# Second products of pairs 7 to 13 two steps behind their first products

## What was changed

Pair `j` has its second product in step `Y_STEP[j]`: `j + 2` for pairs 7 to 13, and `j + 1` for all others. So step 8 has no second product, and step 15 has two, of pairs 13 and 14. The work that a finished tile needs moves with it: `norm_at(s)` names the tiles whose statistics are taken in step `s`. None has its turn in step 9; tiles 4 to 10 are taken one step later than before; step 16 has two (10 and 11). In steps 9 to 14 the tile's turning stands behind the first product, and its int8 product behind the second one. Step 17 makes two int8 products. There is a third `a_t` buffer.

```diff
-        a_t = [sb(f"a_t{b}", [P, 2, D], f16) for b in range(2)]
+        a_t = [sb(f"a_t{b}", [P, 2, D], f16) for b in range(3)]
...
+        Y_LATE = range(7, 14)
+        Y_STEP = [j + 2 if j in Y_LATE else j + 1 for j in range(J - 1)]
+        def y_at(s):
+            return [j for j in range(J - 1) if Y_STEP[j] == s]
+        def residual_at(s):
+            return [j for j in range(J - 1) if Y_STEP[j] + 1 == s and j + 1 not in y_at(s - 1)]
+        def norm_at(s):
+            return [i for i in range(L - 1) if Y_STEP[i + E - 1] + 1 == s]
+        def scaled_late(s):
+            return s - 2 in y_at(s) and s - 1 not in y_at(s)
...
# sync (a_high, a_low and the second products read and write a_t[j % 3] likewise)
-                    after(sp, R["y"], s - 1)
-                    sp.dma_start_transpose(a_t[s % 2][:, :, :].rearrange("p two (k i) -> p (two k) i", i=P),
+                    after(sp, R["y"], s - 2)
+                    sp.dma_start_transpose(a_t[s % 3][:, :, :].rearrange("p two (k i) -> p (two k) i", i=P),
...
# gpsimd, loop over s
-                if BY_DVE_LAST <= s - 5 < T:
-                    biased(s - 5)
+                for i in norm_at(s):
+                    if i >= BY_DVE_LAST:
+                        biased(i)
...
-                if 0 <= s - 5 < T:
-                    x1_rstd(s - 5)
-                if 0 <= s - 7:
-                    summed(s - 7)
-                if 0 <= s - 5:
-                    rounded(s - 5)
-                if 0 <= s - 7:
-                    scatter(s - 7)
+                for i in norm_at(s):
+                    x1_rstd(i)
+                for i in norm_at(s - 2):
+                    summed(i)
+                for i in norm_at(s):
+                    rounded(i)
+                for i in norm_at(s - 2):
+                    scatter(i)
...
# scalar
-                if 0 <= s - 6 < T:
-                    x1_scaled(s - 6)
-                    quantized(s - 6)
+                tiles = norm_at(s - 1)
+                for i in tiles:
+                    x1_scaled(i)
+                if not scaled_late(s):
+                    for i in tiles[:1]:
+                        quantized(i)
...
-                if 0 <= s - 5 < T:
-                    x1_centre(s - 5)
-                if s < J:
-                    silu(s)
+                for i in norm_at(s):
+                    x1_centre(i)
+                silu(s)
+                for i in tiles if scaled_late(s) else tiles[1:]:
+                    quantized(i)
...
# tensor
-                if 0 <= s - 6 < T:
-                    turn_rounded(s - 6)
+                tiles = norm_at(s - 1)
+                if not scaled_late(s):
+                    for i in tiles[:1]:
+                        turn_rounded(i)
...
-                if s < J:
-                    first_product(s, e[s])
+                first_product(s, e[s])
+                for i in tiles if scaled_late(s) else tiles[1:]:
+                    turn_rounded(i)
...
-                if 0 <= s - 6 < T:
-                    int8_product(s - 6)
+                if not scaled_late(s) and len(y_at(s)) < 2:
+                    for i in tiles[:1]:
+                        int8_product(i)
...
-                if 0 < s < J - 1:
-                    second_product(s - 1, e[s - 1])
+                if s < J - 1:
+                    for j in y_at(s):
+                        second_product(j, e[j])
+                        if scaled_late(s) or j + 1 in y_at(s):
+                            for i in tiles[:1]:
+                                int8_product(i)
+                for i in tiles[1:]:
+                    int8_product(i)
...
# vector
-                if 0 <= s - 2 < J:
-                    first_residual(s - 2, tile[s - 2])
-                if 0 <= s - 5 < T:
-                    x1_stats(s - 5)
+                if norm_at(s) and len(y_at(s - 1)) == 2:
+                    x1_stats(norm_at(s)[0])
+                for j in residual_at(s):
+                    first_residual(j, tile[j])
+                    if j - E + 1 in norm_at(s):
+                        x1_stats(j - E + 1)
+                if scaled_late(s - 1):
+                    for i in norm_at(s - 2):
+                        second_scaled(i)
...
-                if 0 <= s - 5 < T:
-                    x1_amax(s - 5)
-                    x1_scale(s - 5)
+                for i in norm_at(s):
+                    x1_amax(i)
+                    x1_scale(i)
...
-                if 0 <= s - 6 < T:
-                    second_scaled(s - 6)
-                if s in A_DMA:
+                tiles = [] if scaled_late(s) else norm_at(s - 1)
+                if len(y_at(s)) == 2:
                     a_low(s)
+                    first_residual(y_at(s)[0], tile[y_at(s)[0]])
+                for i in tiles[:1]:
+                    second_scaled(i)
+                if s in A_DMA and len(y_at(s)) < 2:
+                    a_low(s)
+                for i in tiles[1:]:
+                    second_scaled(i)
```

More of the change, by code:

```diff
@@ L526, in a_high @@
                     act.wait_ge(R["aT"], pe_before(j) + 1)
-                    after(act, R["y"], j - 1)
-                    act.activation(a_t[b][:, 0, :], ps_h[:, b * D:(b + 1) * D], ACT.Copy).then_inc(R["ahi"], 1)
+                    after(act, R["y"], j - 2)
+                    act.activation(a_t[j % 3][:, 0, :], ps_h[:, b * D:(b + 1) * D], ACT.Copy).then_inc(R["ahi"], 1)
             def x1_centre(i):
@@ L724, in second_product @@
                 for k in ks:
-                    a_hi, a_lo = (a_t[b][:, part, k * P:(k + 1) * P] for part in range(2))
+                    a_hi, a_lo = (a_t[j % 3][:, part, k * P:(k + 1) * P] for part in range(2))
                     pe.matmul(ps_y, a_hi, w_at(e0, 0, k, 0, D), start=(k == 0), stop=False)
@@ L1112, in a_low @@
                     dve.wait_ge(R["ahi"], pe_before(j) + 1)
-                    dve.tensor_tensor(a_t[b][:, 1, :], ps_h[:, b * D:(b + 1) * D], a_t[b][:, 0, :], ALU.subtract)\
+                    dve.tensor_tensor(a_t[j % 3][:, 1, :], ps_h[:, b * D:(b + 1) * D], a_t[j % 3][:, 0, :], ALU.subtract)\
                        .then_inc(R["alo"], 1)
```

## What the kernel has to compute

```python
# x: 2048 tokens x 512, f32;  ctx: 4 experts, each one 512 x 512 matrix that serves as gate, up and down weight
xn = layernorm(x)
e = clip(token_id, 0, 24999) // 6250                 # one expert for each token
h = xn @ ctx[e].T                                    # "first product"
y = (silu(h) * h) @ ctx[e].T                         # "second product"
x = x + tanh(g_xattn) * y                            # "first residual", x1
# then on every token, with the FFN weight rounded to int8 by row
t = layernorm(x); s = max|t| / 127
x = x + tanh(g_ffn) * (round(t / s) @ w_int8.T * s * w_step + bias)   # "int8 product"
```

## The kernel as it stood

| | before |
|---|---|
| time, median of 3 | 165.74 us (164.99 to 168.13) |
| profiled execution | 165.86 us, its span 164.1 us |
| TensorE matmul (PE) busy | 148.7 us, 91% |
| VectorE (DVE) busy | 121.4 us, 74% |
| ScalarE (ACT) busy | 102.3 us, 62% |
| GpSimd (POOL) busy | 113.3 us, 69% |
| chain of waits, share of the span | PE 58%, DVE 18%, DMA 8%, issue 5%, ACT 4%, POOL 2% |
| `a_t<-a_nat`, 12 DMA transposes | median 3.1 us from issue to landing |

### One profiled run, no edit

The page is one execution under the profiler, slowest core; times in us unless marked ns, Lnnn a source line. Parts: engine busy times, 40 slices in busy tenths (PEclk is TensorE's granted clock), DMA queues, the critical chain, the costliest instruction groups (busy, mean ns, idle before and its releaser), DMA issues.

```text
span 164.1 us, 2963 instructions
## 1 busy us (share of the span) xinstructions
PE 148.7 (91%) x804; PEld 78.2 (48%) x804; DVE 121.4 (74%) x260; ACT 102.3 (62%) x205; POOL 113.3 (69%) x140
## 2 busy tenths in 40 slices
PE   6949979999998999999999999999999997999900
PEld 2439546555553555444444444444444443466400
DVE  4734958969586775888988988988768777699830
ACT  6945648968975499688788796654544453533400
POOL 6352475778857933359999999959559599588650
PEclk9975899999999999999999999999999999999995
DMA  4997529565697588345996969966862944806030
GB/s 169 299 321 218 212 64 311 155 192 181 177 365 229 131 225 287 64 79 93 119 137 116 162 84 130 161 105 114 120 83 48 129 78 54 128 0 130 2 154 38
DMA packets 31919, 24.05 MB, mean 147 GB/s; under 512 B 24352, under 2 KB 24352, under 8 KB 31904
## 3 DMA queue, kind: packets, MB, share of 16 engines
q1 hardware_dynamic: 28432, 15.47, 39.0%
q0 software_dynamic: 3328, 8.39, 26.4%
q10 hardware_dynamic: 144, 0.01, 0.0%
HBM read 9.71 MB, written 8.39 MB: 110 GB/s over the span
## 4 chain that ended last, share of the span: by engine, by line
PE 58%; DVE 18%; DMA 8%; issue 5%; ACT 4%; POOL 2%; DVEq 1%; SPq 1%; POOLq 0%; ACTq 0%
PE ps_ya L726 8%; PE ps_ya L728 8%; PE ps_ya L727 8%; PE ps_h L704 7%; PE ps_h L703 7%; PE ps_h L702 7%; PE ps_ya L769 6%; DMA ctx_sb<-in_ctx_dram 5%; DVE wt L951 3%; DMA a_t<-a_nat 3%; DVE sil L1102 2%; POOL out_dram L400 2%; PE ps_q L756 1%; ACT ffn_round L466 1%; DVE ffn_max L1142 1%
## 5 line engine op out<-in xcount | busy, mean ns | idle before, releaser
L726 PE MATMUL ps_ya<-wt,a_t 128*128 (+1 forms) x72 | 27.3, 380 | 1.9 <-DMA a_t<-a_nat 1.0
L702 PE MATMUL ps_h<-wt,x_t 128*128 (+1 forms) x76 | 28.8, 379 | 0.0
L703 PE MATMUL ps_h<-wt,x_t 128*128 (+1 forms) x76 | 28.8, 379 | 0.0
L704 PE MATMUL ps_h<-wt,x_t 128*128 (+1 forms) x76 | 28.8, 379 | 0.0
L727 PE MATMUL ps_ya<-wt,a_t 128*128 (+1 forms) x72 | 27.3, 379 | 0.0
L728 PE MATMUL ps_ya<-wt,a_t 128*128 (+1 forms) x72 | 27.3, 379 | 0.0
L396 POOL DMA_INDIRECT out_dram<-ctx_sb,row_of x12 | 22.2, 1849 | 2.3 <-issue 2.3
L1059 DVE SCALAR_TENSOR_TENSOR xg<-ps_ya,y_coef,xg 128x512 f32 (+1 forms) x18 | 13.5, 751 | 12.2 <-PE ps_ya L728 10.7
L335 POOL DMA_INDIRECT xg<-in_x_dram,row_of x16 | 16.1, 1006 | 6.1 <-issue 3.8
L344 POOL TENSOR_TENSOR rs<-ve,half 128x1 f32<-128x1 f32 x16 | 11.6, 727 | 11.2 <-DVE ve L962 7.3
L534 ACT ACTIVATE ctx_sb<-xg,mv 128x512 f32<-128x512 f32 x16 | 11.5, 721 | 11.1 <-DVE mv L1075 9.3
(11 more groups left out here) (177 smaller groups left out, 310.4 us busy)
## 6 DMA issues: line engine op xcount, KB each, us to landing
out_dram<-bias_row SPq DMA_DIRECT2D x4, 1024.0 KB, 4.8
ctx_sb<-in_ctx_dram SPq DMA_DIRECT2D x3, 1024.0 KB, 8.5
ctx_sb<-in_ctx_dram SPq DMA_DIRECT2D x2, 512.0 KB, 3.9
ffn_sb<-in_L_ffn_weight_dram SPq DMA_DIRECT2D x1, 1024.0 KB, 6.1
xg<-in_x_dram,row_of POOLq DMA_INDIRECT x16, 3.6
bias_in<-in_L_ffn_bias_dram SPq DMA_DIRECT2D x1, 256.0 KB, 7.5
out_dram<-ctx_sb,row_of POOLq DMA_INDIRECT x16, 5.8
a_t<-a_nat SPq DMA_TRANSPOSE x12, 3.1
```

The costliest lines, as they stand in the source:

```text
L702: pe.matmul(to, x_hi, hi, start=(k == 0), stop=False)
L703: pe.matmul(to, x_lo, hi, start=False, stop=False)
L704: mm = pe.matmul(to, x_hi, lo, start=False, stop=(k == K - 1))
L726: pe.matmul(ps_y, a_hi, w_at(e0, 0, k, 0, D), start=(k == 0), stop=False)
```

## Expected

TensorE was taken as the bound, busy for 76.00 of 76.00 us from 60 to 136 us. The sum was 165.7 + 1.8 (end) - 0.5 (transpose) = 167.0 us; the forecast was 166.9 us, range 165.0 to 168.6 us.

## Measured

Slower: a run takes 4.4% more time than it did.

The kernel became slower: 172.44 us, median of 10 executions (170.05 to 173.10), beside 165.45 us (162.81 to 168.13) before in the same runs. The ratio is 1.044, 95% interval 1.036 to 1.052.

A forecast was written before the change was run, and what follows sets the result against it.

The forecast's parts named there:

- the right side: Whole kernel: slightly slower, 166.9 us; chance 0.84 for within 2%, 0.13 for slower by over 2%.
- the longer queue on GpSimd: GpSimd's step 18: one more sum and scatter, 3.3 us, put the rounding of tile 14 some 2.6 us later.
- the later placement gains nothing: TensorE, 60 to 136 us: always busy, no transpose of pairs 7 to 13 waited for, so more slack removes nothing.
- The wait of 0.99 us for the transpose of pair 16: Before pair 16's second product: it stays in about half of the executions, worth 0.5 us less at best.
- Nothing else moved: Rest of the kernel: no further change in time beyond the 1.8 us at the end and 0.5 us for the transpose.
- The end takes up about 0.8 us: Last scatter, at 158.22 us: its 0.67 us of issue absorbs roughly 0.8 us of the delay; 1.8 us reach the end.
- its slower case: Step 16's two tiles delay transposes of pairs 16 and 17 by 1 us each, nothing absorbed: 169.5 us; over 2% slower, 0.13.

The follow-up runs named there:

- the kernel with both edits: The changed kernel with tile 11's scaling on VectorE moved behind the residual of pair 16 and GpSimd's scatter of tile 11 left out: 166.34 us, ratio 1.0035.

## Looking back

### Why the prediction was wrong

The prediction said 166.9 us, 1.2 us above the 165.7 us that it started from, with a range of 165.0 to 168.6 us; the kernel took 172.44 us, 7.0 us above the 165.45 us of the kernel before in the same runs. It named the right side and one right term, the longer queue on GpSimd, and missed the larger part of the loss.

The main cause: the two second products in step 15 finish tiles 10 and 11 together, and the VectorE program of the changed kernel puts the scaling of tile 11, which waits for the last matmuls of step 17, ahead of the residual of pair 16, on which the rest of the tail hangs. Behind it GpSimd has one more sum and one more scatter ahead of a rounding for which TensorE waits, and TensorE's idle time there lowers its clock. With that one scaling moved behind the residual the kernel took 165.71 us, 1.013 of the kernel before in place of 1.044; with the scatter of tile 11 also left out (its rows are then not written), 166.34 us, 1.0035 of before, which can't be told from it.

The starts of these kernels differ by up to 4 us without a change in the work there, so the stretches below are counted from the start of the first product of pair 8, in one traced execution of each kernel.

- *TensorE is saturated and the matmuls stay the same, so the later placement gains nothing.* Right that nothing is gained; that it costs nothing, which the sum took for granted, is wrong. Up to the first product of pair 18, with the same matmuls done in both kernels, TensorE took 64.57 us beside 63.84 us, although a wait of 0.99 us had gone from that stretch: 1.7 us of new gaps, two of them waits of 0.50 and 0.18 us for a residual. In the changed kernel this loss lies under the chain through VectorE and GpSimd, for which TensorE then waits in any case. With the scaling moved and the scatter left out TensorE waits for no engine in the tail, and the 0.7 us that it is behind at pair 18 account for the 0.6 us that this kernel still takes more (88.50 beside 87.87 us).
- *The wait of 0.99 us for the transpose of pair 16 stays in about half of the executions, worth 0.5 us less.* TensorE waited for no transpose from that point on in any of the five traced kernels with pairs 7 to 13 late. The 0.5 us did not reach the end, because the gaps above took up more than the wait gave back. How often the wait occurs in the kernel before is not known; one execution of it was traced.
- *One more sum and one more scatter on GpSimd put the rounding of tile 14 2.6 us later.* Right in size. The rounding moved by 4.7 us (79.74 beside 75.00 us); 2.2 us of that came from the residual in front, and the other 2.6 us are this term. Leaving the scatter out, by itself, took 1.7 us from the turning of the tile.
- *Nothing else moved: the sum had no term for VectorE in steps 17 and 18.* This is the step that failed. The prediction saw only that step 16 has more work on VectorE and did not follow what the scaling of the second tile waits for. The residual of pair 16 started 66.1 us from the first product of pair 8 in place of 63.9 us: 2.2 us, and moving the scaling back gave 2.1 us of it.
- *The end takes up about 0.8 us, because the data of the last scatter were ready when GpSimd came to it.* Wrong. The last scatter moved by the same 6.9 us as TensorE's last product (165.12 - 158.22 and 161.98 - 155.07 us); nothing was taken up.
- *TensorE's clock* was left out. After waiting 0.90, 0.70 and 2.01 us within 12 us, TensorE was granted 0.50 in a stretch of 1.7 us and 0.55 in the next 1.6 us, and from the turning of tile 14 to the end the kernel took 1.3 us more (13.34 beside 12.05 us). With that wait filled with matmuls the clock stayed at 1.00 and 1.1 us came back, though the tile was turned no earlier. These sizes are those of the traced executions.

Counted from the first product of pair 8, 2.2 us for VectorE's order, 2.6 us for GpSimd's queue and 1.3 us for the clock make 6.1 us, which is what the trace shows (93.99 - 87.87 us). The prediction had 1.3 us there, the queue less 0.8 and 0.5 us. So it was short by 4.8 us: the order and the clock, which it left out, and the two amounts that it took off. The remaining 0.8 us of the span lie in the start, where the change moves no work. Two of its sums are also off by a little: its terms give 167.0 us and not 166.9 us, and its slower case, with nothing taken up at the end and 2 us for the transposes, gives at least 169.8 us and not 169.5 us.

That slower case named the wrong place too: it let the two tiles of step 16 hold up the transposes of pairs 16 and 17, and neither was waited for. With the double step moved to the middle (only pairs 7 to 10 late, two second products in step 12) the kernel also took 1.044 of before, and the same single move brought it to 1.010 (3.7 us of it behind the moved instruction; the rest lay ahead of it, by a transpose that landed sooner in that execution and a shorter wait in the double step). So the loss goes with the double step in this VectorE order, not with the end of the loop. What a double step in the middle still costs, 2.4 us (90.29 beside 87.87 us), lies on TensorE ahead of the first product of pair 18 and was not taken apart further. How GpSimd's extra sum, 1.26 us, and its extra scatter divide the 2.6 us was read from the trace; only the scatter was taken away.

### What to carry to other kernels

- When work is delayed by a step, look for the step in which it is caught up: there two items meet in programs that were balanced for one, and each engine needs its own check. For every instruction that moves, ask what it waits for and what stands behind it in the same program; an instruction of 0.75 us held up the chain by 2.2 us because of its place.
- Slack is worth something only where a wait stands in the trace. Here the transposes of pairs 7 to 13 had no wait to remove, and the new order opened 1.7 us of gaps on TensorE. To see such a cost, compare where both kernels have done the same matmuls; one product that has moved behind the mark can hide it.
- A wait on TensorE can cost more than its length: price the clock of the matmuls behind it as well. That is also why two repairs can each seem worth more than their share (3.4 us for the scaling moved, 3.0 us for the scatter left out): each contains the same 1.3 us of the clock once.

### What the runs showed of the hardware

- A wait of 2.01 us behind two short ones was followed by a granted clock of 0.50; a wait of 1.59 us with TensorE busy before it (the kernel with the scaling moved) was followed by 1.00, and so was the wait of the changed kernel once matmuls filled it. In the middle of the kernel a wait of 2.12 us was followed by 0.53, and a first product took 4.30 us there and not 2.75 us.
- One sum of two SBUF tiles on VectorE took 2.41 us in the changed kernel, where the median of its four is 0.80 us and in the kernel with both edits 0.69 us. GpSimd was busy through all of it. The Trainium skill, "GPSIMD Engine Reference", section "Specifications", says that the two engines share their SBUF interfaces and that VectorE instructions with two SBUF inputs contend there. This trace fits that with the 2.41 us, but no run isolated it, and it cost nothing, as VectorE waited 1.39 us for TensorE behind it.
- The start of the kernel, up to the first product of pair 8, took between 72.93 and 77.01 us in profiles of kernels with the same order of work up to there: a spread of 4 us, as large as the effects under study. Comparing from a common instruction behind it made 1 us readable.
